# Decoder layer with float32 split in two: one attention step in another order on TensorE, ScalarE and VectorE, and one weight load moved to the odd steps

**Trace summary.** One profiled execution on the slowest core, in us unless ns is written; L12 is line 12 of the kernel. 1 busy time (PEld: TensorE's weight loads), 2 busy tenths in 40 slices (PEclk: granted clock), 3 DMA queues, 4 the chain that ended last, 5 costly groups with the idle time before them and its releaser, 6 DMA issues.

```text
span 2037.0 us, 31062 instructions
## 1 busy us (share of the span) xinstructions
PE 1916.5 (94%) x10146; PEld 1618.2 (79%) x10146; DVE 1357.2 (67%) x2177; ACT 1030.2 (51%) x2265; POOL 977.6 (48%) x771
## 2 busy tenths in 40 slices
PE   8898899889898989888899999999999999999998
PEld 6777777777777777767688888888888888887887
DVE  7677777777777777766766666666666666668132
ACT  3555555555555555545544444444444444446444
POOL 3667666676667676657222222222222222224643
PEclk9999999999999999999899999999999999999999
DMA  7777767677777767768111101111111101103232
GB/s 262 218 198 203 204 198 200 201 196 208 195 204 194 211 204 196 205 192 227 48 45 44 44 31 40 44 44 44 44 44 44 44 29 35 40 8 89 95 116 78
DMA packets 95287, 252.86 MB, mean 124 GB/s; under 512 B 13570, under 2 KB 19842, under 8 KB 86530
## 3 DMA queue, kind: packets, MB, share of 16 engines
q1 hardware_dynamic: 95234, 252.17, 42.5%
HBM read 166.14 MB, written 85.98 MB: 124 GB/s over the span
## 4 chain that ended last, share of the span: by engine, by line
PE 54%; POOL 21%; issue 16%; DVE 4%; ACT 2%; DMA 2%; POOLq 0%; SPq 0%; DVEq 0%; ACTq 0%
PE bank L1315 15%; PE bank L1317 15%; PE bank L1316 15%; POOL pT_lo L466 13%; POOL wq_sin L432 2%; POOL wx_lo L445 2%; POOL wq_rot L429 2%; PE bank L1516 2%; PE bank L1517 1%; PE bank L1561 1%; PE bank L1562 1%; PE bank L1571 1%; DVE probT L973 1%; POOL wo_lo L449 1%; DVE negmax L965 1%
## 5 line engine op out<-in xcount | busy, mean ns | idle before, releaser
L466 POOL TENSOR_TENSOR pT_lo<-pT_lo,pT_hi 128x512 fp32r<-128x512 f32 x320 | 409.8, 1291 | 285.3 <-ACT pT_hi L557 285.2
L984 DVE SCALAR_TENSOR_TENSOR xacc<-bank,rinv,xacc 128x512 f32<-128x512 f32 x504 | 367.8, 741 | 45.1 <-PE bank L1317 45.0
L616 ACT ACTIVATE prob<-bank,negmax 128x640 f32<-128x640 f32 x256 | 203.5, 795 | 303.5 <-DVE negmax L965 301.6
L973 DVE STREAM_TRANSPOSE probT<-prob 128x640 f32<-128x640 f32 x256 | 214.6, 838 | 42.0 <-ACT prob L616 42.0
L557 ACT ACTIVATE pT_hi<-pT_lo 128x512 fp32r<-128x512 f32 x320 | 192.6, 625 | 57.7 <-DMA pT_lo<-turned 57.5
L965 DVE TENSOR_REDUCE negmax<-bank 128x1 f32<-128x640 f32 x256 | 201.2, 786 | 0.4 <-PE bank L1395 0.4
L449 POOL TENSOR_TENSOR xwo_lo<-xwo_raw,xwo_hi 128x512 fp32r<-128x512 f32 x32 | 41.3, 1291 | 332.8 <-ACT xwo_hi L557 332.8
L1315 PE MATMUL bank<-pT_hi,V_hi 128*128 128x512 f32 x320 | 135.2, 422 | 68.2 <-POOL pT_lo L466 68.1
L449 POOL TENSOR_TENSOR xwq_lo<-xwq_raw,xwq_hi 128x512 fp32r<-128x512 f32 x32 | 41.3, 1291 | 285.4 <-ACT xwq_hi L557 285.4
L1315 PEld LDWEIGHTS bank<-pT_hi,V_hi 128*128 128x128 f32 x320 | 60.0, 188 | 116.5 <-POOL pT_lo L466 100.9
L725 ACT ACTIVATE xprob<-xscore,negmax 128x128 f32<-128x128 f32 x256 | 99.4, 391 | 92.0 <-DVE negmax L1137 92.0
(11 more groups left out here) (197 smaller groups left out, 5607.8 us busy)
## 6 DMA issues: line engine op xcount, KB each, us to landing
turned<-probT SPq DMA_DIRECT2D x64, 1280.0 KB, 4.9
pT_lo<-turned SPq DMA_DIRECT2D x256, 320.0 KB, 5.5
w_raw<-in_w SPq DMA_DIRECT2D x64, 256.0 KB, 2.8
wx_raw<-in_wq SPq DMA_DIRECT2D x32, 256.0 KB, 6.7
wo_raw<-in_wo SPq DMA_DIRECT2D x32, 256.0 KB, 2.8
wx_raw<-in_xwv SPq DMA_DIRECT2D x16, 512.0 KB, 3.3
xwk_raw<-in_xwk SPq DMA_DIRECT2D x32, 256.0 KB, 3.5
xwq_raw<-in_xwq SPq DMA_DIRECT2D x32, 256.0 KB, 3.4
```

Of the source, the lines that this page charges most:

```text
L466: g.tensor_tensor(tile, tile.bitcast(F32), four(pT_hi[:, j, :]), ALU.subtract).then_inc(a["pTlo"], 1)
L616: s.activation(prob[:, i % 2, :].rearrange("p (a t) -> p a t", a=2), S_bank[i % 2], ACT.Exp, bias=negmax[:, u % 2, i:i + 1], scale=1.0, ac ...
L973: v.transpose(probT[:, u % 2, :, :, i * 32:(i + 1) * 32], prob[:, i % 2, :].rearrange("p (t j n) -> p j t n", j=4, n=32)).then_inc(a["turn ...
L984: v.scalar_tensor_tensor(xacc[:, 4 * half + i, :], M, rinv[:, k, i:i + 1], xacc[:, 4 * half + i, :], ALU.mult, ALU.add).then_inc(sems["y"], 1)
```

**Timings so far.**

| what | value |
|---|---|
| time, median of 3 (lowest to highest) | 2039.57 us (2037.28 to 2040.04) |
| profiled execution: time, span | 2039.18 us, 2037.0 us |
| busy over the span: TensorE, VectorE, ScalarE, GpSimd | 94%, 67%, 51%, 48% |
| first attention, 300 to 500 us: TensorE, VectorE, ScalarE, GpSimd busy | 179.9, 148.9, 112.3, 137.1 us of 200 |
| the same stretch: granted TensorE clock, DMA share | 1.00, 0.72 |
| second attention and on, 960 to 1900 us: TensorE busy | 929.1 us of 940 |
| `accumulate`, 128x512 (L984) on VectorE | mean 741 ns |
| exponentials of a block (L616) on ScalarE | mean 795 ns |

**Reference program.**

```python
def _L0_attn_ref(x, freqs_cos, freqs_sin, wq, wk, wv, wo, k_cache, v_cache, block_idx):
    DIM, NH, NKV, HD = (512, 32, 8, 128)
    ...
    q = apply_rope((x @ wq.T).reshape(b, l, NH, HD), freqs_cos, freqs_sin)
    k_full = jnp.concatenate([k_cache[block_idx].reshape(-1, NKV, HD), k[0]], axis=0)   # 640 keys
    v_full = jnp.concatenate([v_cache[block_idx].reshape(-1, NKV, HD), v[0]], axis=0)
    ...
    scores = jnp.einsum('bhld,bhtd->bhlt', qh, k_full) / math.sqrt(HD)
    attn = jax.nn.softmax(scores, axis=-1)
    out = jnp.einsum('bhlt,bhtd->bhld', attn, v_full)
    return out.transpose(0, 2, 1, 3).reshape(b, l, NH * HD) @ wo.T

def reference(x, ctx_4096, mask_BxSxS2_bk0, ...):            # x: 8 x 128 x 512, float32
    x = x + _L0_attn_ref(_layernorm(x), ...)                 # the stage of the change
    x = x + _L0_xattn_ref(_layernorm(x), ctx_4096, mask_BxSxS2_bk0, ...)
    x = x + _L0_ffn_ref(_layernorm(x), ...)
    return x
```

**Patch.** The two-way trip through device memory stays as it is. TensorE's step goes from S0 Q01 O0 / S1 Q23 O1 V0 / S2 O2 V1 V2 / S3 O3 V3 V4 to S0 Q01 S1 O0 V0 Q23 S2 V1 V2 O1 S3 V3 O2 O3 V4. ScalarE rounds key tiles 0 and 1 ahead of the first exponentials, 2 ahead of the second, 3 and 4 ahead of the third, and the queries now just after these. VectorE adds output blocks 2 and 3 one step later than before, and its maxima, transpositions and `out_lo` are placed anew. SyncE loads the next output weights in odd steps, where it did so in even ones. No operation is added or removed.

```diff
--- before.py
+++ after.py
@@ -289,15 +289,13 @@
                       .then_inc(s_pT[u % 2], 16)
 
             def a_load(it, u):
-                if u % 2:
-                    return
                 h, hp = it * 4 + u // 2, (u // 2) % 2
-                if not isinstance(h, int) or h + 3 < NH:
+                if u % 2 == 0 and (not isinstance(h, int) or h + 3 < NH):
                     sp.wait_ge(a["rot"], h + 2)
                     sp.dma_start(wq_raw[:, (hp + 1) % 2],
                                  wq[bass.ds(h + 3, 1)].rearrange("a p c n -> (a p) c n"))\
                       .then_inc(s_wqraw[(hp + 1) % 2], 16)
-                if not isinstance(h, int) or h + 2 < NH:
+                if u % 2 and (not isinstance(h, int) or h + 2 < NH):
                     sp.wait_ge(a["wohi"], h + 1)
                     sp.wait_ge(a["wolo"], h + 1)
                     sp.dma_start(wo_raw[:, hp], wo[bass.ds(h + 2, 1)].rearrange("a p n -> (a p) n"))\
@@ -671,13 +669,13 @@
                 if not static or n > 1:
                     out_hi(n - 2)
                 for j in range(4):
-                    for t_ in ((0,), (1,), (2, 3), (4,))[j]:
+                    for t_ in ((0, 1), (2,), (3, 4), ())[j]:
                         prob_hi(t_)
+                    if j == 2 and more2:
+                        act.wait_ge(a["q"], n + 3)
+                        copy(q_hi[:, k], M_bank).then_inc(a["qhi"], 1)
                     if more1:
                         exps(n + 1, u + 1, j)
-                    if j == 1 and more2:
-                        act.wait_ge(a["q"], n + 3)
-                        copy(q_hi[:, k], M_bank).then_inc(a["qhi"], 1)
                     if j == 2 and k == 0:
                         if not static or h + 2 < NH:
                             wq_split(h + 2, hp)
@@ -1017,24 +1015,42 @@
                 static = isinstance(n, int)
                 more1, more2 = (not static or n + 1 < UNITS), (not static or n + 2 < UNITS)
                 here, outs = (not static or n < UNITS), (not static or n > 1)
+                late = not static or n > 2
+
+                def add(m, j):
+
+                    accumulate(a, n - m, (u + 4 - m) % 4, (u - m) % 2, j, W_bank[j % 2], None)
+
                 if here:
                     turn(n, it, u, 3)
+                if late:
+                    add(3, 2)
+                if more1:
+                    maxes(n + 1, 1 - k, 0)
                 if outs:
                     out_lo(n - 1)
+                if late:
+                    add(3, 3)
                 if here:
                     v.reciprocal(rinv[:, u % 4, :], rowsum[:, u % 4, :]).then_inc(a["rinv"], 1)
-                for j in range(4):
-                    if more1:
-                        maxes(n + 1, 1 - k, j)
-                    if j == 1 and more2:
-                        dve.wait_ge(a["qhi"], n + 3)
-                        v.tensor_tensor(q_lo[:, k], M_bank, q_hi[:, k], ALU.subtract).then_inc(a["qlo"], 1)
-                    if outs:
-                        if j == 0:
-                            dve.wait_ge(a["rinv"], n - 1)
-                        accumulate(a, n - 2, (u + 2) % 4, k, j, W_bank[j % 2], None)
-                    if more1 and j < 3:
-                        turn(n + 1, it, u + 1, j)
+                if more1:
+                    turn(n + 1, it, u + 1, 0)
+                    maxes(n + 1, 1 - k, 1)
+                if outs:
+                    dve.wait_ge(a["rinv"], n - 1)
+                    add(2, 0)
+                if more1:
+                    turn(n + 1, it, u + 1, 1)
+                    maxes(n + 1, 1 - k, 2)
+                if more2:
+                    dve.wait_ge(a["qhi"], n + 3)
+                    v.tensor_tensor(q_lo[:, k], M_bank, q_hi[:, k], ALU.subtract).then_inc(a["qlo"], 1)
+                if more1:
+                    turn(n + 1, it, u + 1, 2)
+                if outs:
+                    add(2, 1)
+                if more1:
+                    maxes(n + 1, 1 - k, 3)
                 if u % 2 == 1 and (not static or n // 4 + 1 < UNITS // 4):
                     pair_ = (it + (u // 4 + 1) // 2, (u // 4 + 1) % 2, it * 2 + u // 4 + 2)
                     last_ = static and n // 4 + 2 == UNITS // 4
@@ -1051,6 +1067,8 @@
             for u in range(1, 9):
                 a_step(7, u)
             dve.wait_ge(a["rinv"], UNITS)
+            for i in (2, 3):
+                accumulate(a, UNITS - 2, (UNITS - 2) % 4, UNITS % 2, i, W_bank[i % 2], None)
             dve.wait_ge(a["y"], LAST1 - 4)
             ln_stats(0)
             out_lo(UNITS)
@@ -1452,7 +1470,8 @@
                 static = isinstance(n, int)
                 more1, more2 = (not static or n + 1 < UNITS), (not static or n + 2 < UNITS)
                 values_, outs = (not static or n > 0), (not static or n > 1)
-                for j in range(4):
+
+                def S(j):
                     if more1:
                         if j == 0:
                             pe.wait_ge(a["qlo"], n + 2)
@@ -1460,13 +1479,34 @@
                                 pe.wait_ge(a["Klo"], it * 2 + u // 4 + 2)
                         pe.wait_ge(a["exp"], 4 * n + 4 + j - 1)
                         scores(n + 1, 1 - k, ((u + 1) // 4) % 2, j)
-                    if more2 and j < 2:
-                        queries(n + 2, h + 1, ((u + 2) // 2) % 2, k, (2 * j, 2 * j + 1))
+
+                def Q(*chunks):
+                    if more2:
+                        queries(n + 2, h + 1, ((u + 2) // 2) % 2, k, chunks)
+
+                def O(j):
                     if outs:
                         head_out(n - 2, h - 1, ((u - 2) // 2) % 2, j, W_bank[j % 2])
+
+                def V(*tiles):
                     if values_:
-                        for t_ in ((), (0,), (1, 2), (3, 4))[j]:
+                        for t_ in tiles:
                             pv(n - 1, it, u - 1, t_)
+
+                S(0)
+                Q(0, 1)
+                S(1)
+                O(0)
+                V(0)
+                Q(2, 3)
+                S(2)
+                V(1, 2)
+                O(1)
+                S(3)
+                V(3)
+                O(2)
+                O(3)
+                V(4)
 
             for u in range(9):
                 a_step(0, u)
```

**Predicted.** TensorE's list in the first attention was taken as the bound, with 1.44 us of waits a step; less 0.65 left, 0.79 us over 62 steps is 49, about 46 after the stage's ends: 1994 us, range 1955 to 2032.

**After the run.** Faster: a run takes 4.6% less time than it did.

The changed kernel took 1945.48 us (median of four runs, 1943.27 to 1947.14) beside 2038.64 us before (four runs again): a ratio of 0.9542, 95% interval 0.9526 to 0.9559.

The account below looks back on a forecast made before the run.

Parts of the forecast that it names:

- 0.79 us a step: First attention: net gain forecast per step, 1.44 less 0.65 us; 49 us over 62 steps, about 46 after the stage's ends.
- What bounds the kernel: First attention: TensorE's list is the longest work; only its waits, 1.44 us a step, at most 92 us, can be won.
- The wait for the probabilities' low halves goes almost whole: TensorE, first attention: its wait for the turned probabilities' low halves, 1.02 us a step, was to go almost whole.
- The wait for the value product's low half grows from 0.42 to 0.65 us a step: TensorE, output product: its low half, behind a transposition, addition and maximum on VectorE, keeps TensorE waiting 0.65 us a step.
- The load of the output weights no longer holds the store: SyncE's queue, odd steps: the store is no longer held by the output-weight load, issued only 0.56 us before it.
- The other side, a time near 2060 us from a late fourth maximum: VectorE's late fourth maximum delays exponentials, store and next step over 2 us where key or value halves are made; slower: 0.12.

**Why the change gained 93 us and not 46.**

**The main cause.** The gain is idle time of TensorE in the first attention, 1.47 us in each step (14.37 us before, 12.90 after, over 48 steps), and it took three orders that fit each other. In the kernel before, VectorE stood still 81.4 us in 800, 1.46 us a step, for the rounded queries ahead of the third maximum. Behind this maximum came the third exponentials, behind these the rounding of the fifth probability tile, then its low half, and TensorE waited for that. In one step the maximum started at 537.29 us, the exponentials at 538.11, the rounding at 539.94, the low half at 540.63, and TensorE went on at 541.95 us after 1.53 us of waiting. The change rounds the tiles ahead of the exponentials, puts the queries' subtraction behind the third maximum, and gives the output product more time before it needs the low half of the value product.

Put back one at a time in the changed kernel, ScalarE's order costs 69 us, VectorE's 115 (about two fifths of it through a lower granted clock: 0.74 of 1.84 us a step) and TensorE's 76. Together that is 260 us, far over the 93, so the parts are not terms of a sum. ScalarE's new order alone, put into the kernel before, made it 0.4% slower (2046.6 beside 2037.2 us); the granted clock fell from 1.00 to 0.96 in the stage, which took 0.47 us a step, and without that it would have gained a little (an estimate from the matmul starts). The queries' subtraction alone moved back in the changed kernel cost 130 us. The shares of the 93 us can't be given. What the later additions do by themselves, and what VectorE's or TensorE's new order or the moved subtraction would do alone in the kernel before, was not run.

**The steps that failed.** The forecast had 0.79 us a step; 1.47 us came. Of the 0.68 us that were missing, 0.31 is the wait for the value product's low half, which was to grow to 0.65 us and fell to 0.34. The other 0.37 us is what recorded waits leave out of a stall: they fell by 1.10 us a step, and the step by 1.47. Over 62 steps that is 19 and 23 us of the 47 us by which the forecast was short; the rest lies at the ends of the stage. The next paragraphs take the steps one by one.

**What bounds the kernel: right in kind, too small in size.** The prediction took TensorE as the limit and its recorded waits as all that can be won: 56.5 + 23.5 us in 55.6 steps, 1.44 us a step, 92 us in all, with 12.9 us of work. The measured step of 12.90 us still holds 0.34 us of recorded waiting, so the work is less. In the stall of 1.53 us, matmuls start at 540.04, 541.95 and 542.29 us, where 0.23 us apart would be normal: 1.68 us lost and another 0.11 behind it, 1.79 us in all. Over the 48 steps, matmuls of 512 columns (39 a step) mostly start 0.228 to 0.231 us apart and those of 320 columns (24 a step) 0.146 us. What the starts lie further apart than 0.228 and 0.145 us adds up to 96.0 us before and 25.4 us after, 2.00 and 0.53 us a step, with 12.37 us of work in both kernels. The difference, 1.47 us, is the whole gain of a step. The Trainium skill, Perfetto Trace Analysis, section "Tensor Engine Instruction (MATMUL, LD_WEIGHTS)", says that the recorded end of a matmul is an estimate from its size. The rows agree: a recorded duration of 0.39 us against starts 0.23 us apart.

**The wait for the probabilities' low halves goes almost whole: right, and the early rounding does it.** It went from 56.5 us in 800 to none on TensorE and 0.2 us of a weight load. The reasons given were that the last tile is wanted at the end of the step, that its rounding no longer stands behind the third exponentials, and that the store is no longer held. The early rounding by itself is enough for this wait: with ScalarE's new order alone in the kernel before, none of it was left on TensorE. With ScalarE's old order in the changed kernel it came back, 49.7 us in 700, but for the third tile and not for the last, so the last tile's late place in TensorE's list holds too. What the prediction did not see is that the wait can go and nothing be won: with ScalarE's order alone the wait for the value product's low half was 67.0 us in 700, beside 19.9 us before.

**The wait for the value product's low half grows from 0.42 to 0.65 us a step: wrong.** It fell to 0.34. The prediction put a transposition, an addition and a maximum ahead of this low half and let their lengths stand for its delay. They do stand there, but VectorE no longer stands still 1.46 us a step for the queries, and TensorE comes to the output product later: with TensorE's old order put back this wait was 0.82 us a step. VectorE in a step without key or value work, and then TensorE:

```profile
520.75 0.84 DVE L971 STREAM_TRANSPOSE probT<-prob 128x640 f32<-128x640 f32 x1 [0.95 <-ACT prob L614]
521.52 0.71 DVE L982 SCALAR_TENSOR_TENSOR xacc<-bank,rinv,xacc 128x512 f32<-128x512 f32 x1
522.37 0.82 DVE L963 TENSOR_REDUCE negmax<-bank 128x1 f32<-128x640 f32 x1
523.12 0.68 DVE L976 TENSOR_TENSOR oT_lo<-bank,oT_hi 128x512 fp32r<-128x512 f32 x1
...
524.43 0.39 PE L1333 MATMUL bank<-wo_hi,oT_hi 128*128 128x512 f32 x1
```

The low half ends at 523.80 us, 0.6 us before TensorE comes to it. There are 27 waits in 54 steps: one in two, where VectorE also makes the low half of keys or values and first waits 1.7 us for its rounding, which stands behind the fourth exponentials:

```profile
508.23 0.82 DVE L957 TENSOR_TENSOR V_lo<-V_all,V_hi 128x640 fp32r<-128x640 f32 x1 [1.70 <-ACT V_hi L555]
...
511.90 0.49 PE L1333 MATMUL bank<-wo_hi,oT_hi 128*128 128x512 f32 x1 [0.57 <-DVE oT_lo L976]
```

The prediction read how busy VectorE is, three quarters of the stage, and concluded that it had little room. The row on what VectorE waited for, 81.4 us for the queries, was not read; in the runs, the place of this one operation moved the time by 130 us.

**The load of the output weights no longer holds the store: of small weight.** In the kernel before, the load did stand 0.56 us ahead of the store. Put back alone in the changed kernel it cost 7.6 us, of which 0.6 fell in the 48 middle steps and the rest at the ends of the stage.

**The other side, a time near 2060 us from a late fourth maximum: did not come.** In a step with value work, the transposition that was to be held up ahead of this maximum started at 504.32 us after a wait of 0.35 us, and the maximum at 505.72. The turned tiles kept ScalarE waiting less, not more: it waited for the loads of the turned probabilities 13.8 us in 700, where it was 38.0 us before in the same stretch. A time of 2061 us did come when VectorE's old order was kept beside the other new ones.

**What to carry to other kernels.**

Before costing a reordering, read the waits of the engines off the critical path too: an engine 75% busy that stands still 1.5 us a step for one operand holds up all that is listed behind it, and moving that one operation may be worth more than all that the busy shares suggest. Then judge the orders of all engines together: three won 93 us here, and the one of them that was tried alone lost 9 us, so such a trial by itself is no evidence against the set. To bound what waits can give back on TensorE, use the spacing of matmul starts across a stall and not the recorded idle time, and look at the granted clock of each trial before a loss is put down to the order.

**What the runs showed of the hardware.**

**A stall can cost a second time through the clock, and its length alone does not decide it.** With ScalarE's new order alone, TensorE started matmuls at 504.04 and then at 506.82 us. The granted clock of 506 to 508 us was 0.92 and of 508 to 510 us 0.50, the lower of the two levels (1.2 GHz); over 512 to 514 us it was 1.00 again. With VectorE's order put back, two stalls of nearly the same length went differently. One of a recorded 1.86 us, ending at 510.14 us, was followed by a clock of 1.00. One of 1.88 us was followed by 0.50:

```profile
480.21 0.49 PE L1313 MATMUL bank<-wo_hi,oT_hi 128*128 128x512 f32 x1 [1.88 <-DVE oT_lo L976]
...
482.00:484.00 2.00, 2.00 (x7) 1.54 (x6) 1.48 (x3) 0.87 (x2) 1.28 (x1) 0.50 0.66 277
```

Over 300 to 500 us the granted clock was 0.96 in both of these kernels, and 1.00 before and after the change.

**Two operations of VectorE and GpSimd were longer where an order made them meet in time.** The low half of keys or values on VectorE took a median of 1236 ns before. In the changed kernel it was 886 ns for keys and 826 for values, and the sine products on GpSimd went from 1038 to 739 ns. Rows of the kernel before and then of the changed one (duration least, median, most):

```profile
L953 DVE TENSOR_TENSOR K_lo<-K_all,K_hi x12: 1204/1236/1345, 125.4 to 757.7; 128x640 fp32r<-128x640 f32 x12
L432 POOL TENSOR_TENSOR wq_sin<-wx_raw,ropeq x48: 732/1038/1340, 125.3 to 787.0; 128x256 f32<-128x256 f32 x48
```

```profile
L951 DVE TENSOR_TENSOR K_lo<-K_all,K_hi x14: 826/886/1407, 120.7 to 791.4; 128x640 fp32r<-128x640 f32 x14
L430 POOL TENSOR_TENSOR wq_sin<-wx_raw,ropeq x54: 731/739/762, 118.2 to 789.6; 128x256 f32<-128x256 f32 x54
```

In the kernel before, VectorE's operation (from 527.81 us) lay over GpSimd's sine products (from 527.62). In the changed one, the values' (from 508.23) began 0.14 us before GpSimd's last operation ended (508.37). The Trainium skill, SBUF — State Buffer, section "SBUF: two separate sides", says that a VectorE operation with two inputs in SBUF and a GpSimd operation that reads it share one pair of ports, which one of them holds at a time. The rows agree that both become longer when they meet, by 0.4 us and up to 0.6 us; no run isolated it, and its part in the gain is not known.
